# Spreading index rows over the partitions by TensorE instead of by transfers, in the first dense stage of a graph network

**Trace summary.** One profiled execution on the slowest core, in us unless ns is written; L12 is line 12 of the kernel. 1 busy time (PEld: TensorE's weight loads), 2 busy tenths in 40 slices (PEclk: granted clock), 3 DMA queues, 4 the chain that ended last, 5 costly groups with the idle time before them and its releaser, 6 DMA issues. The chain is left out here.

```text
span 5399.0 us, 116506 instructions
## 1 busy us (share of the span) xinstructions
PE 4005.7 (74%) x29310; PEld 3537.5 (66%) x29310; DVE 4300.8 (80%) x13362; ACT 2793.8 (52%) x8236; POOL 3115.4 (58%) x2653
## 2 busy tenths in 40 slices
PE   4765888888888888877878755676788477775776
PEld 4664667677777776766677754666787466674665
DVE  6886999999999999987776648999533387776998
ACT  5775555555555555548975535666322133334666
POOL 1112888888888888860025546666455477773232
PEclk8786898888888888889998976656777588777899
DMA  7997111111111111106643336777444233335555
GB/s 204 204 201 154 34 39 31 38 32 38 31 35 35 35 35 35 24 9 204 224 129 63 64 42 226 244 243 244 84 56 54 33 42 43 43 39 158 195 194 174
DMA packets 671979, 541.37 MB, mean 100 GB/s; under 512 B 355764, under 2 KB 526076, under 8 KB 671406
## 3 DMA queue, kind: packets, MB, share of 16 engines
q1 hardware_dynamic: 585630, 463.38, 30.8%
q0 software_dynamic: 86032, 73.97, 9.5%
HBM read 291.83 MB, written 245.21 MB: 99 GB/s over the span
## 5 line engine op out<-in xcount | busy, mean ns | idle before, releaser
L309 ACT ACTIVATE d_H<-d_X,d_shift,d_rstd 128x96 f32<-128x96 f32 (+2 forms) x2352 | 905.4, 463 | 526.3 <-DVE d_shift L304 524.7
L490 PE MATMUL d_psV<-K,d_H 128*96 128x128 f32 (+1 forms) x1568 | 308.7, 330 | 605.4 <-ACT d_H L309 604.1
L699 POOL DMA_INDIRECT e_X<-x,e_index x392 | 440.9, 1125 | 492.3 <-DMA e_index<-idx 366.3
L1652 ACT COPY e_OT<-e_psZ 128x512 f32<-128x512 f32 (+1 forms) x980 | 535.1, 582 | 244.1 <-PE e_psZ L1764 235.5
L1872 DVE TENSOR_TENSOR e_prod<-e_T,e_ak 128x2048 f32<-128x2048 f32 x294 | 654.4, 2281 | 4.7 <-issue 4.4
L1895 DVE TENSOR_REDUCE e_R<-e_prod 128x32 f32<-128x2048 f32 x294 | 653.1, 2278 | 0.0
L490 PEld LDWEIGHTS d_psV<-K,d_H 128*96 128x96 f32 (+1 forms) x1568 | 186.6, 147 | 689.2 <-ACT d_H L309 548.6
L1630 POOL TENSOR_TENSOR e_outer_v<-e_ak 128x1024 f32<-128x1024 f32 x294 | 607.8, 2467 | 0.7 <-PE e_psZ L1764 0.7
L1607 POOL TENSOR_TENSOR e_outer_p<-e_XA 128x1024 f32<-128x1024 f32 x294 | 570.0, 1967 | 7.4 <-PE e_psZ L1764 5.6
L250 DVE BATCH_NORM_STATS2 d_bn<-d_X 128x6 f32<-128x160 f32 (+1 forms) x1568 | 414.9, 313 | 145.1 <-POOL d_X L562 64.0
L1777 PE MATMUL e_psU<-e_OT,W 128*64 128x128 f32 x7840 | 457.9, 277 | 0.5 <-ACT e_OT L1652 0.5
(11 more groups left out here) (233 smaller groups left out, 11322.6 us busy)
## 6 DMA issues: line engine op xcount, KB each, us to landing
d_X<-x SPq DMA_DIRECT2D x388, 320.0 KB, 6.3
x<-d_Y SPq DMA_DIRECT2D x194, 320.0 KB, 7.9
p<-d_Y SPq DMA_DIRECT2D x97, 384.0 KB
d_Pt<-p SPq DMA_DIRECT2D x97, 384.0 KB
t<-e_zero SPq DMA_DIRECT2D x97, 320.0 KB
d_T<-t SPq DMA_DIRECT2D x97, 320.0 KB
out<-d_Y SPq DMA_DIRECT2D x97, 320.0 KB
e_EQ<-same SPq DMA_DIRECT2D x388, 64.0 KB
```

Source lines behind the costliest of these rows:

```text
L309: return nc.scalar.activation(out_ap, in_ap, ACT.Relu, bias=self.shift[0:n, b, q:q + 1], scale=self.rstd[0:n, b, q:q + 1])
L490: nc.tensor.transpose(psV[0:96, b % 2, q * n:(q + 1) * n], H[0:n, b, q // 2, at:at + 96], ident[0:n, 0:n])
L699: return pool.indirect_dma_start(out=out_ap, out_offset=None, in_=tab, in_offset=bass.IndirectOffsetOnAxis(ap=index, axis=0))
L1652: nc.scalar.copy(OT[:, t.slot % 2, h, :, 0:n], psZ[:, (h + 1) % 2, :].rearrange("p (c q) -> p c q", c=4)[:, :, 0:n]).then_inc(q["half_out" ...
```

**Timings so far.**

| what | value |
|---|---|
| time, median of 3 runs | 5410.82 us (5408.38 to 5412.49) |
| the profiled execution's own time | 5400.72 us |
| its span | 5399.0 us |
| the first dense stage | about 25 to 505 us |
| 130 to 300 us: VectorE busy | 139.10 of 170 us |
| 130 to 300 us: TensorE, ScalarE, GpSimd busy | 122.56, 120.86, 26.81 us |
| 130 to 300 us: granted TensorE clock | 0.73 of full |
| 130 to 300 us: moved | 34.17 MB, 201 GB/s |
| comparisons in 40 us, in most stretches of 60 to 450 us | 9 |
| output products of one tile, clock high (from 63.11 us) | 1.58 us |
| output products of one tile, clock low (from 197.34 us) | 2.88 us |
| transposes of one tile, 201.79 to 203.31 us | 1.5 us |
| write of the unique indices, mean of 84 / the last tile, alone | 0.535 / 0.157 us |

**Computes.**

```python
h = jnp.maximum(_layernorm(x, axis=-1), 0.0)
# dense part of layer 0: scalars h[:, :64] @ L_s, vectors h[:, 64:] @ L_v (per component)
x = x + dense(h)          # table x1; the edge stage adds its messages later
```

```python
eq = (index[:, None] == index[None, :])       # 128 x 128, stored to the table "same"
rep = (eq * strictly_lower).max(axis=1)       # 1 where an earlier edge has the same index
unique = index + rep * (junk - index)         # repeats are sent to a junk row
```

**Change tried.** The two transfers per tile that write an index row to all partitions are taken out. VectorE widens the index column to float at lag 1 (`colf`), and GpSimd multiplies it with the identity into a diagonal matrix for each of the two columns (`diag`, lag 1). TensorE multiplies a matrix of ones with each diagonal at lag 2, which leaves the index row on every partition, in columns of the output banks in PSUM that the output products don't use. VectorE compares from PSUM, at lag 3 instead of 2. As these banks are shared, the output products of a tile wait for the comparison that reads them, and the spreading waits for the add of an earlier tile.

```diff
--- before.py
+++ after.py
@@ -335,12 +335,13 @@
                 HsT, HvT = sb("HsT", [P, 2, 256]), sb("HvT", [96, 2, 512])
                 Y = sb("Y", [P, NB, G, 192 if kind == 1 else D])
                 if kind == 0:
-                    col, row = sb("col", [P, NB, 2], I32), sb("row", [P, NB, 2, P], I32)
+                    col, colf = sb("col", [P, NB, 2], I32), sb("colf", [P, NB, 2])
+                    diag, ones = sb("diag", [P, 2, 2, P]), sb("ones", [P, P])
                     eq, early = sb("eq", [P, NB, 2, P]), sb("early", [P, 2, 2, P])
                     off, rep, moved = sb("off", [P, 2]), sb("rep", [P, 2]), sb("moved", [P, 2])
                     uniq = sb("uniq", [P, NB, 2], I32)
                     index_in, index_stored = ring_sems("ix_in"), ring_sems("ix_stored")
-                    ix = {n: sem("ix_" + n) for n in ("compared", "masked", "counted", "offset", "moved", "ready")}
+                    ix = {n: sem("ix_" + n) for n in ("widened", "ones", "spread", "rows", "compared", "masked", "counted", "offset", "moved", "ready")}
                 if kind == 2:
                     Pt, Gt, X2 = sb("Pt", [P, NB, G, 192]), sb("Gt", [P, 2, G, 96]), sb("X2", [P, NB, G, D])
                 if kind == 3:
@@ -408,9 +409,6 @@
                             if positive(t.n - (NB - 1)):
                                 sp.wait_ge(ix["ready"], t.n - (NB - 1))
                             sp.dma_start(col[0:n, b, :], idx2[bass.ds(t.n * P, n), :]).then_inc(index_in[b], 16)
-                            for a in range(2):
-                                sp.dma_start(row[0:n, b, a, 0:n], idx2T[a:a + 1, bass.ds(t.n * P, n)].broadcast_to([n, n]))\
-                                  .then_inc(index_in[b], 16)
                         t = tile(5)
                         if t:
                             n, b = t.rows, t.slot
@@ -470,6 +468,8 @@
                 @block.tensor
                 def _(pe):
                     ws, wv = w(weights[0]), w(weights[1])
+                    if kind == 0:
+                        pe.wait_ge(ix["ones"], 1)
                     if kind == 3:
                         wv = wv.rearrange("p (k c) -> p k c", k=2)
                         pe.wait_ge(padded, 2)
@@ -477,6 +477,19 @@
                         ws = ws.rearrange("p (q c) -> p q c", q=2)
 
                     def step(tile):
+                        t = tile(2) if kind == 0 else None
+                        if t:
+                            n, b = t.rows, t.slot % 2
+                            pe.wait_ge(ix["spread"], t.n + 1)
+
+                            if positive(t.n - 1):
+                                pe.wait_ge(ix["compared"], t.n - 1)
+                            if positive(t.n - 3):
+                                pe.wait_ge(summed, t.n - 3)
+                            for a in range(2):
+                                mm = nc.tensor.matmul(psO[0:n, 2 * b + a, 2 * D:2 * D + n], ones[0:n, 0:n], diag[0:n, b, a, 0:n],
+                                                      start=True, stop=True)
+                            mm.then_inc(ix["rows"], 1)
                         t = tile(TURN)
                         if t:
                             n, b = t.rows, t.slot
@@ -512,6 +525,9 @@
 
                                 if positive(t.n - 1):
                                     pe.wait_ge(summed, t.n - 1)
+                                if kind == 0:
+
+                                    pe.wait_ge(ix["compared"], min(t.n + 3, tiles) if isinstance(t.n, int) else t.n + 3)
                                 ns = 96 if kind == 1 else S
                                 for p in range(2):
                                     o = psO[0:n, (b % 2) * 2 + p, 0:2 * width].rearrange("p (q c) -> p q c", q=2)
@@ -525,7 +541,18 @@
                 if kind == 0:
                     @block.gpsimd
                     def _(pool):
+                        nc.gpsimd.memset(ones[:, :], 1.0).then_inc(ix["ones"], 1)
+
                         def step(tile):
+                            t = tile(1)
+                            if t:
+                                n, b = t.rows, t.slot
+                                pool.wait_ge(ix["widened"], t.n + 1)
+
+                                if positive(t.n - 1):
+                                    pool.wait_ge(ix["rows"], t.n - 1)
+                                nc.gpsimd.tensor_tensor(diag[0:n, b % 2, :, 0:n], repeat(ident[0:n, 0:n], 1, 2), repeat(colf[0:n, b, :], 2, n),
+                                                        ALU.mult).then_inc(ix["spread"], 1)
                             t = tile(3)
                             if t:
                                 n, b = t.rows, t.slot
@@ -630,16 +657,23 @@
 
                             nc.vector.tensor_scalar(off[0:n, :], col[0:n, b, :], -1.0, junk[0:n, :], ALU.mult, ALU.add)\
                                 .then_inc(ix["offset"], 1)
-                        t_ = tile(2)
+                        t_ = tile(1)
                         if t_:
                             n, b = t_.rows, t_.slot
-                            dve.wait_ge(index_in[t_.slot], (t_.turn + 1) * 48)
+                            dve.wait_ge(index_in[t_.slot], (t_.turn + 1) * 16)
+                            if positive(t_.n - (NB - 1)):
+                                dve.wait_ge(ix["compared"], t_.n - (NB - 1))
+                            nc.vector.tensor_copy(colf[0:n, b, :], col[0:n, b, :]).then_inc(ix["widened"], 1)
+                        t_ = tile(3)
+                        if t_:
+                            n, b = t_.rows, t_.slot
+                            dve.wait_ge(ix["rows"], t_.n + 1)
                             if positive(t_.turn):
                                 dve.wait_ge(index_stored[t_.slot], t_.turn * 32)
                             if positive(t_.n - (NB - 1)):
                                 dve.wait_ge(ix["masked"], t_.n - (NB - 1))
-                            nc.vector.tensor_tensor(eq[0:n, b, :, 0:n], row[0:n, b, :, 0:n], repeat(col[0:n, b, :], 2, n),
-                                                    ALU.is_equal).then_inc(ix["compared"], 1)
+                            nc.vector.tensor_tensor(eq[0:n, b, :, 0:n], psO[0:n, (b % 2) * 2:(b % 2) * 2 + 2, 2 * D:2 * D + n],
+                                                    repeat(colf[0:n, b, :], 2, n), ALU.is_equal).then_inc(ix["compared"], 1)
                         if t:
                             n, b = t.rows, t.slot
                             dve.wait_ge(ix["counted"], t.n + 1)
```

**Estimate beforehand.** The prediction took transfers as the bound before, and TensorE's chain at the low clock as the main loss after. It took 4.9 us a step, 98 steps x 0.37 us = 36 us more: 5446 us, range 5385 to 5510.

**Outcome.** The kernel now needs 4.1% more time.

| | before | after |
|---|---|---|
| time, median | 5411.65 us (4 runs) | 5633.45 us (5628.53 to 5635.28, 4 runs) |
| ratio to before | | 1.041 (95% interval 1.0397 to 1.0423) |
| span of the profiled execution | 5399.0 us | 5631.8 us |
| the edge stage's first memset starts (the first dense stage is over) | 493.0 us | 629.0 us |
| first to last start of the edge stage's vector-map products | 1870.9 us | 1962.0 us |

The change makes the kernel 222 us slower. The profiled spans differ by 232.8 us, and the rows split this in three: 136.0 us in the first dense stage, where the change acts; 91.1 us in the edge stage behind it, whose code was not touched; 5.7 us in all the rest.

What follows compares the result with a forecast made beforehand.

Steps and rivals of the forecast that it cites:

- The new copy of the index column: VectorE, each step where the change acts: an added widening copy, estimated at 0.15 us, as the small product beside it.
- the sum: Whole kernel: 98 steps x 0.37 us = 36 us more, giving 5446 us; no other stage was counted.
- The wait of the products for the comparison, and of the spreading for the add: TensorE: output products may start only after their step's comparison, then the add waits; hidden at high clock, not at low.
- 6.1 us a step at the low clock: TensorE at 1.2 GHz: 2.88 us output products + 1.7 + 1.5 us for the two new products.
- 4.9 us for all: Step where the change acts: about 5.3 us with half the time low, taken as 4.9 for slack between clock changes.
- The extra work of VectorE: VectorE's step: 4.14 us without transfer waits, about 4.6 us with the copy and the stretched write of unique indices.
- the write of the unique indices: VectorE beside GpSimd's added operation of about 0.72 us: some 0.35 us more stretching of this write.
- The relief of the transfers: DMA, 130 to 300 us: without the row transfers, 128 of about 898 KB per tile, transfers alone allow about 3.9 us.
- The clock: TensorE where the change acts: granted clock 0.73 as before, so about half the time at the low clock.

**Why the prediction was wrong in its size.**

The direction, slower, was right; 5446 us with a range up to 5510 us was far from the measured 5633.45 us. Two steps failed. The new copy of the index column was priced as work alone, without the wait for its input, and the sum stopped at the end of the stage that the change touches.

**The main cause, missed.** The forecast priced the widening copy by its own 0.15 us (it took 0.17 us) and didn't ask when its input arrives. The copy needs the index column one step earlier than the comparison did before, and the column's 1 KB transfer is issued late in the step: behind VectorE's add, a load and a store of 320 KB each. In one step the copy started 5.3 us after that issue, when VectorE had been idle for 0.78 us, and on average VectorE waited 0.75 us a step for the column. With the column's load moved to the head of the step and nothing else changed, the first dense stage ended at 536.0 instead of 629.0 us and the kernel took 5540.91 instead of 5633.45 us: 93 of the stage's 136 us. The bytes ahead are not the reason by themselves: with the column issued ahead of its step's 640 KB, a copy was still held up until 8.8 us after the issue. What helped, as far as the rows show, was the earlier issue, before the wait for the add.

**The second cause, also missed.** The forecast ended with the stage that the change touches. The edge stage behind it took 91 us more. In its loop one VectorE sum in six took 7.3 instead of 1.23 us, because a gap of 0.2 to 0.5 us ahead of it let it meet three products on GpSimd. With GpSimd made to wait for the sums, the long ones vanished and the kernel took 5531.75 us; with only four small memsets added to VectorE's program ahead of that stage they vanished too (edge stage 1871.4 instead of 1962.0 us), and the gap stood five tiles earlier, where the products start 2.2 us or more after the sum. So it is the place of VectorE's instructions, not the work of the change, that brought the meeting about. What in the stream of instructions opens the gap was not shown. The Trainium skill, SBUF — State Buffer, section "Who interferes with whom", states that a VectorE instruction with two SBUF inputs contends with a GpSimd instruction that reads SBUF, that the port pair they share is an exclusive lock, and that the order of issue decides which of the two blocks. The rows agree that one blocks the other, but the starts in the profile don't tell who waits: the 7.09 us sum started 0.39 us before the products and yet ended after all three.

**The wait of the products for the comparison, and of the spreading for the add.** The forecast took these waits for the main loss: 6.1 us a step at the low clock, which it shaded to 4.9 us for all. They exist: VectorE waited 0.53 us a step for the products, and two adds stood 5.95 us apart where the clock was low. That this is near the 6.1 us of the forecast is luck. Its sum of output products, transposes and spreading had no term for VectorE's add, which stands in the same chain with 0.79 us, and it took 1.7 + 1.5 = 3.2 us for transposes and spreading, which there took 2.26 us together. And the waits stood largely in the column's shadow. Spread rows in a PSUM bank of their own, which ends both waits, moved the end of the stage by 9.3 us while the column was late, which is not clear of what kernels with the same dense stage differ (629.0 to 638.6 us), and by 22 us (536.0 to 514.0) once it was early.

**The extra work of VectorE.** This term was right in size: forecast 0.15 us for the copy and 0.35 us for the write of the unique indices running beside GpSimd; measured 0.17 us for the copy and 0.13 us for that write, and 0.27 us for the small product before it, which the forecast didn't name. VectorE worked 0.57 us a step more. Its free step before, 4.14 us, and this make 4.7 us, more than the 4.53 us that the transfers had held it to. With the column early, the rows in a bank of their own and GpSimd waiting in the edge stage, a step took 4.73 us, the stage still ended at 514.0 us against 493.0 us, and the kernel took 5409.39 us, level with the kernel before.

**The relief of the transfers.** Right, and worth little. The share of the DMA engines fell from 97.6% to 53.9%, and VectorE's waits for node rows and index rows, 0.49 us a step together, vanished. These waits were all that it could give, since VectorE worked 3.71 us of the 4.53 us step already.

**The clock.** The forecast took the granted clock of before, 0.73. It was 0.68 in the changed kernel, 0.80 with the column loaded first and 0.87 with the column first and the rows in a bank of their own. TensorE's busy time hardly moved between these three (119.51, 123.08 and 126.80 of 170 us). No run changed the clock alone, so what it costs by itself in this stage stays open.

**What to carry to other kernels.**

When a consumer moves to an earlier step, look up when its input is issued, behind which wait and behind which transfers, and price it by the time from there to its landing, however small the transfer is. A wait that shows in the rows is worth only what the next wait behind it leaves: remove the one that stands last first. And when two engines meet near a shared resource in a loop, profile the stages behind an edit as well, since a shift of a program by a few instructions can turn a harmless order into a costly one, as four small memsets did in reverse here; a wait that fixes the order made it safe here.

**What the hardware showed that was not expected.**

- Between two VectorE sums without another engine to wait for, the spacing at one tile was 1.32 us in the kernel before and 1.67 us in the kernel after. The gap came back at the same tile of every turn of the loop, 1.42 us from sum to sum from the second turn on. Four memsets more ahead of the stage moved it to another tile. In a kernel with the dense stage 93 us shorter but the same VectorE program (the column loaded first) the busy time of the second sum was the same 209.3 us.
- A VectorE sum that meets three GpSimd products in a row ended after all three (7.09 us against 1.23 us), and was not let in between them. By the starts in the profile it was 0.39 us ahead of the products, and 0.64 us ahead in the later turns of the loop (7.34 us). Where it was 0.74 us ahead, the sum took 1.23 us and GpSimd's three products 5.96 instead of 5.61 us.
- A 1 KB transfer took 5.3 us from its issue to the instruction that waited for it, where its step's 640 KB had been issued ahead of it, and in another kernel 8.8 us where they had been issued behind it.
